# Graph layer: node features read feature-major, centred in place in SBUF, with six PSUM banks for results

### Which function is being tuned?

```python
x:    50000 x 512 float32        src, dst: 12500 int32, dst sorted
w:    512 x 1024 float32

h = maximum(layernorm(x), 0)                     # eps 1e-5, no affine part
summed = segment_sum(h[src], dst, 50000)
neighbor_mean = summed / maximum(deg, 1)
message = concatenate([h, neighbor_mean], -1)    # 50000 x 1024
out = x + relu(einsum('of,nf->no', w, message))
```

### What does the change do?

The host passes x a second time as xt, with features on partitions, in groups of three tiles, and w with its contraction axis on partitions. Per group, the means of the nodes are spread over the partitions by three TensorE transposes into one bank (ps_m); VectorE subtracts them from the turned x in place (x_turned, SBUF); ScalarE takes the relu as the high part, VectorE the low part, each in one instruction of 128x1536. The division by the standard deviation moves behind the product: the edge row is multiplied by has_edges times the standard deviation, and the last relu has the reciprocal as its scale. Two columns of the former ps_a1 hold the root and the standard deviation; six banks hold results. xn now lies over d_all. The transposes of w are dropped.

```diff
-        w_rows = sb("w_rows", [P, OC, 2 * F])
+        w_rows = sb("w_rows", [P, KW, O])
...
-        agg_hi, agg_lo, h_hi, h_lo = op_hi, op_lo, op_hi, op_lo
+        agg_hi, agg_lo = op_hi, op_lo
...
-        xn = sb("xn", [P, XR, U, F])
+        xn = d_all[:, 0:XR * U * F].bitcast(F32).rearrange("p (s u f) -> p s u f", s=XR, u=U)
+        x_turned = sb("x_turned", [P, 3, FC, GW])
+        h_hi = sb("h_hi", [P, 2, FC, GW], F32R)
+        h_lo = sb("h_lo", [P, 2, FC, GW], F32R)
...
-        hn = sb("hn", [P, 3, F])
...
-        ps_t = [pb("ps_t0"), pb("ps_t1")]
-        ps_y = [pb("ps_y0"), pb("ps_y1"), *ps_h, *ps_a]
-        ps_w = [ps_t[0], ps_t[1], ps_y[0], ps_y[1]]
+        ps_m = pb("ps_m")
+        ps_y = [ps_h[0], ps_h[1], ps_a[0], pb("ps_y3"), pb("ps_y4"), pb("ps_y5")]
+        n_root, n_std = ps_a[1][:, 0:U], ps_a[1][:, U:2 * U]
...
+            def load_turned(it, g):
+                if not g_inside(it, g):
+                    return
+                it, g = later((it, g), XR, 0)
+                u, rows = g_shape(it, g)
+                sp.dma_start(x_turned[:, g % 3, :, 0:u * rows],
+                             xt[bass.ds(it * XR + g, 1), :, :, 0:u * rows].rearrange("a p c n -> p (a c) n")).then_inc(xt_loaded[g % 3], 16)
...
+                if g_inside(it, s + 3):
+                    sp.wait_ge(n_lo, it * XR + s + 1)
+                    load_turned(it, s + 3)
...
-            def n_norm(it, k):
...
-                nc.scalar.activation(hn[0:rows, k % 3, :], xn[0:rows, g, k % U, :], ACT.Relu,
...
-            def n_high(it, k):
...
-                nc.scalar.activation(h_hi[:, n_place(k), :, 0:rows],
...
+            def n_high(it, g):
+                if not g_inside(it, g):
+                    return
+                early = is_first(it) and g < 2
+                it, g = later((it, g), XR, 0)
+                u, rows = g_shape(it, g)
+                act.wait_ge(n_centered, it * XR + g + 1)
+                if not early:
+                    act.wait_ge(n_product, it * NB + (g - 1) * U)
+                nc.scalar.activation(h_hi[:, g % 2, :, 0:u * rows], x_turned[:, g % 3, :, 0:u * rows], ACT.Relu).then_inc(n_hi, 1)
...
-                nc.scalar.activation(y[0:rows, n_place(k), :], y[0:rows, n_place(k), :], ACT.Relu).then_inc(n_relu, 1)
+                nc.scalar.activation(y[0:rows, n_place(k), :], y[0:rows, n_place(k), :], ACT.Relu,
+                                     scale=n_small[0:rows, (k // U) % 3, 4, k % U:k % U + 1]).then_inc(n_relu, 1)
...
-                norm_first = is_first(it) and k < U
-                n_high(it, k + 1)
-                if norm_first:
-                    n_norm(it, k + 2)
                 if not (is_first(it) and k == 0):
                     n_relu_step(it, k - 1)
-                if not norm_first:
-                    n_norm(it, k + 2)
+                if k % U == 0:
+                    n_high(it, k // U + 1)
...
+            def n_root_step(it, g):
+                if not g_inside(it, g):
+                    return
+                it, g = later((it, g), XR, 0)
+                u, rows = g_shape(it, g)
+                dve.wait_ge(n_sd, it * XR + g + 1)
+                nc.vector.reciprocal(n_root[0:rows, 0:u], n_small[0:rows, g % 3, 0, 0:u]).then_inc(n_chain, 1)
             def n_chain_step(it, g):
-                if isinstance(it, int) and it * NB + g * U >= NT:
+                if not g_inside(it, g):
                     return
                 it, g = later((it, g), XR, 0)
-                rows = n_rows(it, g * U)
-                u = U if rows == P else 1
-                dve.wait_ge(n_sd, (it * XR + g) + 1)
-                for n in range(CHAIN):
-                    chain_op(n, n_small[0:rows, g % 3, :, 0:u], n_mv[0:rows, g % 3, 0:u, :], n_chain,
-                             (it * XR + g) * CHAIN)
+                u, rows = g_shape(it, g)
+                vr, q, c, r = (n_small[0:rows, g % 3, m, 0:u] for m in range(1, 5))
+                var, root, std = n_mv[0:rows, g % 3, 0:u, 1], n_root[0:rows, 0:u], n_std[0:rows, 0:u]
+                base = (it * XR + g) * CHAIN
+                dve.wait_ge(n_chain, base + 1)
+                nc.vector.scalar_tensor_tensor(out=vr, in0=var, scalar=EPS, in1=root, op0=ALU.add,
+                                               op1=ALU.mult).then_inc(n_chain, 1)
+                dve.wait_ge(n_chain, base + 2)
+                nc.vector.tensor_tensor(q, vr, root, ALU.mult).then_inc(n_chain, 1)
+                dve.wait_ge(n_chain, base + 3)
+                nc.vector.tensor_scalar(c, q, -0.5, 1.5, ALU.mult, ALU.add).then_inc(n_chain, 1)
+                dve.wait_ge(n_chain, base + 4)
+                nc.vector.tensor_tensor(r, c, root, ALU.mult).then_inc(n_chain, 1)
+                dve.wait_ge(n_chain, base + 5)
+                nc.vector.reciprocal(std, r).then_inc(n_chain, 1)
+            def n_scale_step(it, g):
+                if not g_inside(it, g):
+                    return
+                it, g = later((it, g), XR, 0)
+                u, rows = g_shape(it, g)
+                dve.wait_ge(n_chain, (it * XR + g + 1) * CHAIN)
+                nc.vector.tensor_tensor(n_small[0:rows, g % 3, 5, 0:u], has_edges[0:rows, bass.ds((it * XR + g) * U, u)],
+                                        n_std[0:rows, 0:u], ALU.mult).then_inc(n_scale, 1)
+            def n_center(it, g):
+                if not g_inside(it, g):
+                    return
+                it, g = later((it, g), XR, 0)
+                u, rows = g_shape(it, g)
+                dve.wait_ge(n_means, it * XR + g + 1)
+                dve.wait_ge(xt_loaded[g % 3], (it * 2 + g // 3) * 16 + 16)
+                means = ps_m[:, 0:u * rows].unsqueeze(1).to_broadcast([P, FC, u * rows])
+                nc.vector.tensor_tensor(x_turned[:, g % 3, :, 0:u * rows], x_turned[:, g % 3, :, 0:u * rows], means,
+                                        ALU.subtract).then_inc(n_centered, 1)
+            def n_low(it, g):
+                if not g_inside(it, g):
+                    return
+                it, g = later((it, g), XR, 0)
+                u, rows = g_shape(it, g)
+                dve.wait_ge(n_hi, it * XR + g + 1)
+                nc.vector.scalar_tensor_tensor(out=h_lo[:, g % 2, :, 0:u * rows], in0=x_turned[:, g % 3, :, 0:u * rows], scalar=0.0,
+                                               in1=h_hi[:, g % 2, :, 0:u * rows].bitcast(F32), op0=ALU.max,
+                                               op1=ALU.subtract).then_inc(n_lo, 1)
...
-            def n_low(it, k):
...
-                nc.vector.tensor_tensor(h_lo[:, n_place(k), :, 0:rows],
...
-                                               scalar=has_edges[0:rows, bass.ds(it * NB + k, 1)],
+                                               scalar=n_small[0:rows, (k // U) % 3, 5, k % U:k % U + 1],
...
-                low_first = is_first(it) and k < U
-                if low_first:
-                    n_low(it, k + 1)
                 if not (is_first(it) and k == 0):
                     n_edge_part(it, k - 1)
+                if k % U == 0:
+                    n_center(it, k // U + 1)
+                if is_first(it) and k == 0:
+                    dve.wait_ge(e_out, TE)
+                    n_root_step(0, 0)
+                    n_chain_step(0, 0)
+                    n_scale_step(0, 0)
+                if k % U == 1:
+                    n_low(it, k // U + 1)
+                n_stats_step(it, k + 2 * U)
                 if k % U == U - 1:
+                    stats = it * NB + k + 2 * U + 1
+                    dve.wait_ge(n_stats, min(stats, NT) if isinstance(it, int) else stats)
+                    n_root_step(it, k // U + 1)
                     n_aggr_step(it, k // U + 2)
-                if not low_first:
-                    n_low(it, k + 1)
-                if k % U == 0:
                     n_chain_step(it, k // U + 1)
-                n_stats_step(it, k + 2 * U + 1)
+                    n_scale_step(it, k // U + 1)
...
-            def turn_w(n):
...
-                    last = nc.tensor.transpose(ps_w[n % 4][:, b * P:(b + 1) * P], w_rows[:, b, c * P:(c + 1) * P], ident[:, :])
...
-            def n_turn(it, k):
...
-                    last = nc.tensor.transpose(ps_t[k % 2][:, c * P:c * P + rows], hn[0:rows, k % 3, c * P:(c + 1) * P],
+            def n_mean_rows(it, g):
+                if not g_inside(it, g):
+                    return
+                first = is_first(it) and g == 0
+                it, g = later((it, g), XR, 0)
+                u, rows = g_shape(it, g)
+                pe.wait_ge(n_aggr, it * XR + g + 1)
+                if not first:
+                    pe.wait_ge(n_centered, it * XR + g)
+                for v in range(u):
+                    last = nc.tensor.transpose(ps_m[:, v * P:v * P + rows], n_mv[0:rows, g % 3, v, 0:1].to_broadcast([rows, P]),
                                                ident[0:rows, 0:rows])
```

(136 more changed lines are left out.)

### Where does the old version spend its time?

One profiled execution on the slowest core, in us unless ns is written; L12 is line 12 of the kernel. 1 busy time (PEld: TensorE's weight loads), 2 busy tenths in 40 slices (PEclk: granted clock), 3 DMA queues, 4 the chain that ended last, 5 costly groups with the idle time before them and its releaser, 6 DMA issues.

```text
span 1668.8 us, 31409 instructions
## 1 busy us (share of the span) xinstructions
PE 1623.1 (97%) x7865; PEld 1292.1 (77%) x7865; DVE 1370.9 (82%) x3457; ACT 957.0 (57%) x1657; POOL 1156.7 (69%) x1221
## 2 busy tenths in 40 slices
PE   4999999999999999999999999999999999999997
PEld 3888888877777777777777777777777777777776
DVE  5999999978888878878877888777888887788785
ACT  2666666655555555555555555555555555555554
POOL 6677777537767777776777776777776777776775
PEclk8999999999999999999999999999999999999999
DMA  5677766835455554455555445455455555445442
GB/s 138 182 183 195 182 182 181 247 107 188 170 180 174 171 182 170 169 179 176 171 180 173 168 173 182 169 181 175 169 172 182 170 176 180 169 170 183 170 154 92
DMA packets 98031, 288.56 MB, mean 173 GB/s; under 512 B 32240, under 2 KB 32660, under 8 KB 98008
## 3 DMA queue, kind: packets, MB, share of 16 engines
q1 hardware_dynamic: 55576, 239.19, 40.7%
q0 software_dynamic: 42432, 49.12, 12.8%
HBM read 239.31 MB, written 128.39 MB: 220 GB/s over the span
## 4 chain that ended last, share of the span: by engine, by line
PE 40%; issue 19%; DVE 19%; ACT 10%; POOL 7%; DMA 1%; POOLq 1%; DVEq 1%; ACTq 0%; SPq 0%
PE ps_t L1142 9%; DVE n_small L818 7%; ACT hn L593 6%; DVE a_out L1058 4%; PE ps_a L1124 4%; PE ps_a L1125 4%; PE ps_a L1127 4%; PE ps_h L1127 4%; PE ps_h L1125 4%; PE ps_h L1124 4%; POOL slot_of_node L458 4%; ACT op_hi L610 4%; PE ps_y L1124 2%; POOL xe L454 2%; PE ps_y L1125 2%
## 5 line engine op out<-in xcount | busy, mean ns | idle before, releaser
L538 POOL TENSOR_TENSOR xn<-xn,a_out 128x512 f32<-128x512 f32 x391 | 502.9, 1286 | 310.4 <-ACT a_out L700 296.0
L610 ACT ACTIVATE op_hi<-ps_t 128x512 fp32r<-128x512 f32 x391 | 233.6, 597 | 438.9 <-PE ps_t L1142 437.4
L527 POOL DMA_INDIRECT xe<-edge_rows,node_idx x391 | 397.2, 1016 | 68.3 <-issue 39.0
L1124 PE MATMUL ps_a<-w_hi,op_hi 128*128 128x512 f32 x912 | 380.0, 417 | 2.1 <-DVE op_lo L942 2.1
L1125 PE MATMUL ps_a<-w_lo,op_hi 128*128 128x512 f32 x912 | 361.2, 396 | 0.0
L1027 DVE TENSOR_TENSOR op_lo<-ps_t,op_hi 128x512 fp32r<-128x512 f32 x391 | 268.9, 688 | 59.1 <-ACT op_hi L610 55.8
L593 ACT ACTIVATE hn<-xn,n_small 128x512 f32<-128x512 f32 x391 | 314.8, 805 | 1.3 <-DVE n_small L827 1.3
L700 ACT ACTIVATE a_out<-a_out 128x512 f32<-128x512 f32 x391 | 245.3, 627 | 116.1 <-DVE a_out L1058 115.5
L839 DVE BATCH_NORM_STATS2 n_bn<-xn 128x6 f32<-128x512 f32 x391 | 267.1, 684 | 0.0
L1142 PEld LDWEIGHTS ps_t<-ident,hn 128*128 128x128 f32 x1564 | 185.3, 141 | 105.3 <-ACT hn L593 56.1
L1142 PE MATMUL ps_t<-ident,hn 128*128 128x128 f32 x1564 | 241.6, 277 | 14.3 <-ACT hn L593 5.8
(11 more groups left out here) (102 smaller groups left out, 2087.1 us busy)
## 6 DMA issues: line engine op xcount, KB each, us to landing
xn<-x SPq DMA_DIRECT2D x130, 768.0 KB, 4.3
out<-xn SPq DMA_DIRECT2D x130, 768.0 KB, 3.3
edge_rows<-a_out SPq DMA_DIRECT2D x98, 256.0 KB, 3.7
xe<-edge_rows,node_idx POOLq DMA_INDIRECT x391, 3.9
d_all<-sorted_dst SPq DMA_DIRECT2D x16, 384.0 KB, 4.3
w_rows<-w SPq DMA_DIRECT2D x2, 1024.0 KB, 11.2
xe<-x,edge_idx POOLq DMA_INDIRECT x98, 4.8
slot_of_node<-edge_idx POOLq DMA_INDIRECT x98, 4.2
```

Of the source, the lines that this page charges most:

```text
L527: pool.indirect_dma_start(gathered[0:rows, r, :], None, a_dram, bass.IndirectOffsetOnAxis(node_idx[0:rows, (k // U) % 3, k % U:k % U + 1], 0),
L538: nc.gpsimd.tensor_tensor(place, place, y[0:rows, n_place(k), :], ALU.add).then_inc(n_added, 1)
L610: nc.scalar.activation(h_hi[:, n_place(k), :, 0:rows], ps_t[k % 2][:, :].rearrange("p (c n) -> p c n", c=FC)[:, :, 0:rows], ACT.Copy).then ...
L1124: nc.tensor.matmul(ps[0:rows, :], hi[:, c, 0:rows], w_hi[:, w0 + c, :], start=(c == 0), stop=False)
```

### How fast was the old version?

| | |
|---|---|
| time, median of three runs | 1671.54 us (1670.07 to 1674.7) |
| the profiled execution: span | 1668.8 us |
| busy: TensorE matmul / VectorE / ScalarE / GpSimd | 97% / 82% / 57% / 69% |
| 1000 to 1600 us, VectorE / GpSimd busy | 480 us / 425 us of 600 us |
| 1000 to 1600 us, share of the DMA engines, GB/s | 0.51, 175 GB/s |
| granted TensorE clock, 1000 to 1600 us | 1.00 |
| L818, 128x3, node stage / 128x2, edge stage | median 1165 ns / 133 ns (mean 134 ns) |
| L527, GpSimd issues a gather, node stage | mean 1016 ns |
| L848, three aggregations of a group | 0.30 us together |
| L942, low part in the edge stage, both operands in SBUF, 128x512 | mean 673 ns |

### Did it help?

Run time went up by 2.4%.

The changed kernel takes 1711.87 us in the median of four runs (1710.15 to 1712.44), the kernel before, over its four, 1670.91 us: a ratio of 1.0244, 95% interval 1.023 to 1.0257. It is slower by 41 us. The profiled execution has a span of 1710.1 us against 1668.8 us.

The account below looks back on a forecast made before the run. Three engines near 9 us (TensorE 9.0, VectorE 8.9, GpSimd up to 9.3) were to settle at 9.4 us a group: 0.6 us x 130 = 78 us less, plus some 3 us from weight transposes, giving 1590 us (1535 to 1655, eight chances in ten).

Parts of the forecast that it names:

- the wait for GpSimd's addition: Node stage, VectorE's small operation at L818: 1.14 us against 134 ns in the edge stage; gone with the root in PSUM.
- seven small operations of 0.2 us: VectorE's group in the node stage: small operations at 0.2 us each, besides 0.3 us of aggregation, in a sum of 8.9 us.
- The prices of VectorE's large passes: VectorE's node-stage group: statistics 3 x 0.62, edge part 3 x 0.66, centring 1.7, low part 1.7 us.
- three engines that block each other: Node stage: three engines near 9 us a group, blocking each other, should settle at about 9.4 us a group.
- Low part: VectorE's node-stage pass with two SBUF operands: inherits the wait for GpSimd's addition, up to 1.0 us.
- the 1.7 us that the prediction allowed for: Node stage: GpSimd's addition stands back during the low part, raising GpSimd's sum from 7.6 to 9.3 us a group.
- The strongest way to the other side: Node stage: low part waits a full addition, edge parts wait for late additions; VectorE's group 10.3 us, kernel 1710 us; slower 0.09.
- TensorE's floor: Node stage: TensorE's time falls from about 10.0 us a group to 3 x 2.89 + 0.3 = 9.0 us.
- The transposes of the weights: Dropping these transposes was to give some 3 us.
- DMA share: Node stage: a third load per group (768 KB) brings it from 0.51 to about 0.68, which should not bind.

### Why was the prediction wrong?

**The main cause.** The changed kernel is slower because VectorE now sets the pace, and one of its small operations waits some 0.95 us in nearly every group of three tiles for GpSimd's addition, which starts just before it. It is the fourth step of the chain for the reciprocal standard deviation, a TENSOR_SCALAR over 128x3 with source and result in SBUF: 1133 ns in the node stage. With nothing changed but its source moved to PSUM it took 160 ns, and the whole kernel 1592.9 us, against 1711.9 us with the wait and 1670.9 us before the change.

**The step that failed.** The prediction said that the wait for GpSimd's addition would go once the root of the chain lay in PSUM. It took only operations with two operands in SBUF to be exposed, and so it set down 0.3 us of aggregation and seven small operations of 0.2 us, 1.7 us in all; they measured 2.54 us a group. Before the change the chain's first such operation (a SCALAR_TENSOR_TENSOR with two SBUF operands) had taken that wait, 1.14 us, and the TENSOR_SCALAR two places behind it 0.17 us, since by then the addition was over. The first operation shielded the second in nearly every group, but not in all. Once in 130 groups the addition of the kernel before started just ahead of the TENSOR_SCALAR instead:

```profile
377.18 1.29 POOL L538 TENSOR_TENSOR xn<-xn,a_out 128x512 f32<-128x512 f32 x1
377.29 1.20 DVE L823 TENSOR_SCALAR n_small<-n_small 128x3 f32<-128x3 f32 x1
```

There it took 1.20 us, against a median of 169 ns. So the trace before did show that it was exposed, in a place outside the window of 600 to 1500 us from which means were taken. The change put PSUM operands under every two-operand step of the chain and left the one-source step as it was.

This agrees with the Trainium skill, page "SBUF — State Buffer", section "Who interferes with whom": it lists tensor_scalar among the operations that can take the port pair that VectorE shares with GpSimd, when their operands meet certain conditions, and, in a rule of its own, VectorE instructions with two SBUF inputs against GpSimd instructions that read SBUF. The page also says "Issue order, not op shape, decides who blocks". The traces agree: an addition that started inside the low part took 2.24 us and not 1.30 us, and the small operation that started inside an addition took 1.14 us and not 0.17 us.

**The size.** The prices of VectorE's large passes held. Together with 1.7 us for the small operations they made 8.9 us a group. The kernel with the source in PSUM showed 9.4 us: 0.39 us more in front of the low part, where VectorE waits for ScalarE's high part, and 0.1 us in the small operations; the mean was 9.38 us, where 9.4 us had been forecast for three engines that block each other, and the time 1592.9 us, where 1590 us had been forecast. That agreement belongs to a kernel without the wait, and the change as it was made has it; the 0.5 us on top of the list had been put down to that blocking, and what showed was mostly the wait for ScalarE. The wait explains the difference: over the whole node stage 10.26 - 9.35 = 0.91 us a group, times 130 groups, 118 us; 119 us were measured.

**Low part.** The prediction feared that the low part (VectorE's pass over 128x1536), with both operands in SBUF, would inherit the wait of up to 1.0 us. In the changed kernel it did not, 1.76 us each time, but only because no addition was under way when it started. With the small operation's source in PSUM three of 96 did start inside an addition, and took 2.11 to 2.13 us. What the low part does in every group is hold GpSimd back, by 0.95 us of the 1.7 us that the prediction allowed for, and that moves the next addition closer ahead of the small operation. With one operand of the low part in PSUM (other values, the same work) the kernel took 1679.1 us, 33 us less; but with the small operation's source in PSUM as well it took 1591.7 us, only 1.3 us less than without that second edit. Keeping the centred values in SBUF is therefore not what makes the change slow.

**The strongest way to the other side.** As the strongest case against itself the prediction named 1710 us and a VectorE group of 10.3 us, and both came. That is luck, as the mechanism was another one: it had the low part wait a full addition, and edge parts wait for late additions. The changed kernel's low part did not wait for additions at all, and in the window of 600 to 1500 us no wait of an edge part for an addition is listed.

**Why the same wait did not hurt before.** The kernel before also had 1.0 us of it in each group. With GpSimd's additions cut to 8 of 512 columns (the others are left without the addition) that kernel took 1629.4 us, so its wait cost 40 us. With the same cut the changed kernel took 1591.1 us, so there the wait cost 121 us. TensorE's own 9.7 us a group covered most of the wait before; taking the transposes away removed the cover. The prediction had taken the whole 10.0 us before for TensorE's floor; 0.3 us of them were this wait. Without additions in the way, the change is worth 1629.4 - 1591.1 = 38 us; with them it loses 41 us. (The figure of 1591.1 us is from one run.)

**Small terms.** The transposes of the weights were expected to give 3 us. They gave nothing that can be told from the scatter: the edge output that is 88th of 98 is scaled at 320.76 us in the kernel before and at 319.90 us in the changed one, but at 319.05 us in the kernel before with additions of 8 columns, which has these transposes too. Between the stages the change lost 5.5 us instead. From the 88th edge output to the last it takes 39.07 us in place of 33.50 us. Three of these outputs wait for a store of edge rows, 5.8 us together, as no edge output of the kernel before does:

```profile
331.17 0.69 ACT L657 ACTIVATE a_out<-ps_a,rdeg_col 128x512 f32<-128x512 f32 x1 [3.07 <-DMA edge_rows<-a_out]
...
334.87 0.69 ACT L657 ACTIVATE a_out<-ps_a,rdeg_col 128x512 f32<-128x512 f32 x1 [1.79 <-DMA edge_rows<-a_out]
```

The first three loads of the turned x, 768 KB each, are issued on the same queue at 311.86, 316.01 and 318.27 us. Later VectorE centres the first group (1.74 us) ahead of the scan of the last edge tile. That these two make up the delay was read from the trace and not tested. A tile of the node stage took 900 / 270 = 3.33 us before, not 3.34 us. The third transfer a group raised the DMA share from 0.51 to 0.68, as forecast. It does not set the pace: with the source in PSUM the same transfers ran at 9.38 us a group and a share of 0.71.

### What carries over to other kernels?

A tiny VectorE operation that takes a microsecond, with no idle time ahead of it, may be standing behind GpSimd; look for a GpSimd instruction that ends when it ends. When such waits are to be removed from a chain, every operation of the chain that touches SBUF alone needs a look, one-source ones too: the first to wait shields those behind it, and their mean and median stay low. Their longest duration over the whole trace gives them away (1198 ns here, against a median of 169 ns). And before work is taken from the engine that sets the pace, count what the next engine loses to waits, since those begin to cost their full size.

### What did the hardware show that was not expected?

A VectorE TENSOR_SCALAR with one source, over three elements a partition, waits for the end of a GpSimd TENSOR_TENSOR when source and result are in SBUF (1133 ns in the mean), and does not when the source is in PSUM (160 ns, though 122 of 130 started inside an addition). TENSOR_TENSOR operations of the same size with one of two operands in PSUM never waited (158 to 166 ns in the mean; in the changed kernel 107 of 130 of one of them started inside an addition), nor did a RECIPROCAL from SBUF into PSUM (184 ns).

GpSimd's addition was stretched from 1.29 to 2.24 us only by the low part with two SBUF operands; the centring, also 128x1536 and with its second operand in PSUM, left an addition that began within it at 1.29 us. The low part holds GpSimd's gathers as well: in the changed kernel and in the one with the small operation's source in PSUM, nine of the ten gathers that started inside it took 2.10 to 2.59 us in place of 1.03 us, and all five took 1.03 us where one operand of the low part was in PSUM.
